# Gathered rows in a spread order, and a new order of statistics, squares and second-layer groups

**Profile.** How to read it: one execution, slowest core, us unless ns; L and a number is a source line. 1 busy time by engine, 2 the same in 40 slices (tenths; PEclk the granted TensorE clock), 3 DMA queues, 4 the chain that set the end, 5 groups by cost and what they waited for, 6 DMA issues and landing times.

```text
span 246.4 us, 3941 instructions; the slowest of 8 cores (237.8 to 246.4 us)
## 1 busy us (share of the span) xinstructions
PE 163.0 (66%) x1508; PEld 80.9 (33%) x1508; DVE 159.4 (65%) x388; ACT 111.9 (45%) x145; POOL 41.6 (17%) x48
## 2 busy tenths in 40 slices
PE   0030049997105668996999998575999999689200
PEld 0020025542002224341545643142646544236100
DVE  3978752747984269999738779936387787427300
ACT  2020001994700138577757795465144666546300
POOL 8933700000640011121110001611000000000000
PEclk9999999999955999999999999979799999899955
DMA  5999999994999997598999998999997468597996
GB/s 82 286 320 347 305 311 327 336 325 190 308 299 331 317 337 252 208 305 296 266 312 345 303 321 249 318 310 316 304 345 249 165 151 248 202 257 251 308 332 197
DMA packets 13267, 69.15 MB, mean 281 GB/s; under 512 B 3032, under 2 KB 3160, under 8 KB 13248
## 3 DMA queue, kind: packets, MB, share of 16 engines
q1 hardware_dynamic: 9056, 51.63, 66.2%
q0 software_dynamic: 4032, 17.27, 21.6%
q10 hardware_dynamic: 160, 0.00, 0.0%
HBM read 51.63 MB, written 25.69 MB: 314 GB/s over the span
## 4 chain that ended last, share of the span: by engine, by line
DMA 40%; PE 33%; DVE 8%; issue 4%; ACT 3%; SPq 2%; POOL 2%; another core or an unknown queue 1%; POOLq 0%
DMA shifted<-in_x,index 20%; DMA pairs<-in_x 14%; PE slot L748 10%; PE l_slot L723 10%; PE slot L703 9%; DMA out<-pairs 6%; DVE pairs L617 4%; DVE bn L515 2%; POOL shifted L381 2%; ACT pairs L408 2%; PE slot L723 2%; SPq L319 1%; ACT square_out L397 1%; PE l_slot L724 1%
## 5 line engine op out<-in xcount | busy, mean ns | idle before, releaser
L748 PE MATMUL slot<-pairs,w_plain 64*64 64x448 f32 x200 | 89.0, 573 | 8.2 <-DVE pairs L617 6.7
L749 PE MATMUL slot<-pairs,w_plain 64*64 64x448 f32 x200 | 89.1, 574 | 0.0
L703 PE MATMUL slot<-shifted,w_swapped 64*64 64x448 f32 x200 | 86.3, 556 | 3.1 <-remote 3.0
L704 PE MATMUL slot<-shifted,w_swapped 64*64 64x448 f32 x200 | 86.8, 558 | 0.0
L723 PE MATMUL l_slot<-pairs,w_scaled 64*64 64x448 f32 x200 | 79.1, 568 | 0.7 <-ACT pairs L408 0.7
L724 PE MATMUL l_slot<-pairs,w_scaled 64*64 64x448 f32 x200 | 79.0, 568 | 0.0
L515 DVE BATCH_NORM_STATS2 bn<-pairs 128x6 f32<-128x448 f32 x112 | 61.8, 612 | 5.7 <-DMA pairs<-in_x 5.7
L397 ACT ACTIVATE square_out<-pairs,shift_guess 128x1792 bf16<-128x1792 f32 (+1 forms) x32 | 51.2, 1599 | 25.2 <-DVE pairs L617 24.2
L617 DVE TENSOR_SCALAR_CACHE_REDUCE pairs<-slot,bias 128x896 f32<-128x896 f32 x39 | 44.7, 1145 | 26.0 <-PE slot L704 25.8
L381 POOL DMA_INDIRECT shifted<-in_x,index x28 | 28.0, 998 | 128.0 <-PE slot L704 58.2
L408 ACT ACTIVATE pairs<-l_slot,bias 128x896 f32<-128x896 f32 x39 | 37.8, 994 | 13.7 <-PE l_slot L724 13.7
(11 more groups left out here) (97 smaller groups left out, 163.5 us busy)
## 6 DMA issues: line engine op xcount, KB each, us to landing
pairs<-in_x SPq DMA_DIRECT2D x28, 896.0 KB, 17.0
out<-pairs SPq DMA_DIRECT2D x28, 448.0 KB, 6.6
out<-pairs SPq DMA_DIRECT2D x12, 896.0 KB, 7.4
out<-pairs SPq DMA_DIRECT2D x8, 224.0 KB, 4.8
shifted<-in_x,index POOLq DMA_INDIRECT x28, 24.4
params<-in_parameters SPq DMA_DIRECT2D x2, 119.5 KB, 3.5
offs<-in_offsets ACTq DMA_DIRECT2D x2, 0.5 KB, 2.6
```

The source lines that it names most:

```text
L703: nc.tensor.matmul(into[HIGH, :], weight[LOW, :], piece[LOW, :], start=False, stop=True)
L704: ins = nc.tensor.matmul(into[LOW, :], weight[HIGH, :], piece[HIGH, :], start=False, stop=True)
L748: nc.tensor.matmul(into[LOW, :], weight[LOW, :], piece[LOW, :], start=True, stop=False)
L749: ins = nc.tensor.matmul(into[HIGH, :], weight[HIGH, :], piece[HIGH, :], start=True, stop=False)
```

**Old kernel.**

| | before |
|---|---|
| median of 3 runs (range) | 250.56 us (249.04 to 250.82) |
| profiled execution, its own time | 248.16 us |
| its span, slowest core (all cores) | 246.4 us (237.8 to 246.4) |
| TensorE matmul busy | 163.0 us, 66% |
| VectorE busy | 159.4 us, 65% |
| ScalarE busy | 111.9 us, 45% |
| GpSimd busy | 41.6 us, 17% |
| DMA moved | 69.15 MB, mean 281 GB/s |
| share of the chain that ended last | DMA 40%, PE 33%, DVE 8% |

**Task.**

```python
# x: (64, 64, 112, 112) f32; _gn normalises over 32 groups of 2 channels and all pixels
# offsets[c] = (dh, dw), a = floor(6c/64) for c < 32, else floor(6 - 6c/64), angle = 2 pi c / 8
# dh = round(a cos(angle)), dw = round(a sin(angle))
# layer 0: each channel of the normalised image is shifted by its offset (zeros outside), then mixed
x = x + einsum('bchw,co->bohw', sampled(_gn(x)), weight) + bias
# layer 1: a sparse mixture of channels (8 taps for each output channel)
x = x + einsum('oc,bchw->bohw', w_full, _gn(x))
```

**Modification.** The rows of `shifted` are put in a spread order: row 32q + 4e + b holds channel 32q + 8b + e (with q = 0 or 1 in an image, e from 0 to 7, b from 0 to 3). Start indices, offsets, masks, the swapped weights and the swapped means follow that order; two small matmuls bring offsets and weights into it at the start. The second chain of pair 0 is moved from behind pair 1's first groups to the end of pair 0. All seven duos of pair 0 go behind pair 1's groups, and pair 2 has five behind it in place of seven. The next pair's statistics stand behind even groups only, ScalarE evacuates one group more in pair 2, and its squares come after its evacuations.

```diff
-DUOS_AFTER = [(0,) * 7, (0, 0, 1, 1, 1, 1, 1), (1,) * 7, (1,) * 7]
-STATS_AFTER = [(0, 0, 0, 4, 0, 0, 4, 0, 4, 0, 4, 0, 4, 0), (1, 2, 2, 3, 2, 3, 3, 3, 3, 3, 3, 0, 0, 0),
-               (0, 0, 1, 2, 2, 2, 3, 3, 3, 4, 4, 4, 0, 0), (0,) * 14]
+DUOS_AFTER = [(0,) * 7, (1,) * 7, (0, 0, 1, 1, 1, 1, 1), (1,) * 7]
+STATS_AFTER = [(0, 0, 0, 4, 0, 0, 4, 0, 4, 0, 4, 0, 4, 0), (5, 0, 5, 0, 4, 0, 5, 0, 4, 0, 5, 0, 0, 0),
+               (2, 0, 4, 0, 4, 0, 6, 0, 6, 0, 6, 0, 0, 0), (0,) * 14]
-GROUPS_BY_SCALAR = [(1, 3, 5, 7, 9, 11, 13), (1, 3, 7, 11), (3, 7, 11), ()]
+GROUPS_BY_SCALAR = [(1, 3, 5, 7, 9, 11, 13), (1, 3, 7, 11), (1, 3, 7, 11), ()]
+QUADRANT, SPREAD = 32, 8
+SPREAD_STEP = QUADRANT // SPREAD
...
-        chains = [("x", 0)]
-        for n in range(1, PAIRS):
+        chains = [("x", 0), ("x1", 0), ("x", 1)]
+        for n in range(2, PAIRS):
...
# GpSimd
-            nc.gpsimd.iota(start[:], [[CHUNK, CHUNKS]], base=HALO, channel_multiplier=PLANE)
+            nc.gpsimd.iota(row[:], [[0, 1]], base=0, channel_multiplier=1)
+            nc.gpsimd.iota(start[:], [[CHUNK, CHUNKS]], base=HALO, channel_multiplier=0)
...
# ScalarE, group g of pair n
                     if g == 0 and n > 1:
                         square(n - 1, GROUPS - 1, GROUPS)
-                    elif g == GROUPS - 1:
-                        square(n, g - 1, g)
-                    elif g > 0 and g % CHUNK_GROUPS == 0:
-                        square(n, g - CHUNK_GROUPS, g)
...
                     if n > 0 and by_scalar(n * GROUPS + g):
                         layer0(n * GROUPS + g)
+                    late = 1 if 0 < n < PAIRS - 1 else 0
+                    if g >= CHUNK_GROUPS and g % CHUNK_GROUPS == late:
+                        square(n, at - CHUNK_GROUPS, at)
+                    if g == GROUPS - 1:
+                        square(n, g - 1, g)
                 if n == 0:
                     square(0, GROUPS - 1, GROUPS)
+                    x1_root(0)
                     x_root(1)
...
# VectorE, after the groups of pair 0
-                    next_pieces(1, taken, PIECES)
+                    next_pieces(1, taken, PIECES - 6)
+                    x1_moments(0)
+                    next_pieces(1, PIECES - 6, PIECES - 4)
+                    x1_variance(0)
+                    next_pieces(1, PIECES - 4, PIECES - 2)
+                    dve.wait_ge(w1_taken, 1)
+                    x1_weights(0)
+                    next_pieces(1, PIECES - 2, PIECES)
+                    x1_bias(0)
                     x_variance(1)
-                    dve.wait_ge(w1_taken, 1)
                     x_weights(1)
...
# TensorE
-                nc.tensor.matmul(bank[others, SWAPPED_STATS:SWAPPED_STATS + 3], group_mean[rows, :],
+                nc.tensor.matmul(bank[others, SWAPPED_STATS:SWAPPED_STATS + 3], spread_mean[rows, :],
...
+            for rows in (LOW, HIGH):
+                nc.tensor.matmul(slots[1][rows, 0, 0:C], spread[rows, :], params[rows, W0_ROW:W0_ROW + C],
+                                 start=True, stop=True)
+                ins = nc.tensor.matmul(slots[1][rows, 1, 0:2], spread[rows, :], offs_f[rows, 0, :], start=True, stop=True)
...
                 if n == 0:
+                    x1_group_stats(0)
+                    x1_mean_product(0)
                     x_group_stats(1)
```

More of the change, by code:

```diff
@@ L103, in build @@
         group_mean = sb("group_mean", [P, C])
+        spread_mean = sb("spread_mean", [P, C])
+        spread = sb("spread", [P, C])
         group_share = sb("group_share", [P, C])
@@ L124, in build @@
         offs = sb("offs", [P, 2], i32)
-        offs_f = sb("offs_f", [P, 2])
-        flat_shift = sb("flat_shift", [P, 1])
-        unmoved = sb("unmoved", [P, 1])
+        offs_f = sb("offs_f", [P, 2, 2])
+        flat_shift = sb("flat_shift", [P, 2])
+        unmoved = sb("unmoved", [P, 2])
+        row = sb("row", [P, 1], i32)
+        row_parts = sb("row_parts", [P, 3], i32)
+        row_channel = sb("row_channel", [P, 2])
         to_other = sb("to_other", [P, 1])
@@ L141, in build @@
         params_loaded, offsets_loaded = sem("params_loaded"), sem("offsets_loaded")
+        spread_ready, spread_done = sem("spread_ready"), sem("spread_done")
         matrices_ready, w1_spread, w1_placed = sem("matrices_ready"), sem("w1_spread"), sem("w1_placed")
@@ L242, in x_turns @@
             return [("stats", x_chain(n)), ("mean", x_chain(n))]
-        turns = x_turns(0) + x_turns(1)
+        turns = x_turns(0) + [("stats", x1_chain(0)), ("mean", x1_chain(0))] + x_turns(1)
         for n in range(1, PAIRS):
             for g in range(GROUPS):
-                if g == 2:
+                if n > 1 and g == 2:
                     turns.append(("stats", x1_chain(n - 1)))
-                if g == 4:
+                if n > 1 and g == 4:
                     turns.append(("mean", x1_chain(n - 1)))
@@ L363, in _ @@
         def _(pool):
-            nc.gpsimd.iota(start[:], [[CHUNK, CHUNKS]], base=HALO, channel_multiplier=PLANE).then_inc(starts_ready, 1)
+            nc.gpsimd.iota(row[:], [[0, 1]], base=0, channel_multiplier=1).then_inc(starts_ready, 1)
+            nc.gpsimd.iota(start[:], [[CHUNK, CHUNKS]], base=HALO, channel_multiplier=0).then_inc(starts_ready, 1)
             for j in range(CHUNKS):
@@ L439, in _ @@
                         layer0(g)
-                    if g == 2 and n > 0:
+                    if g == 2 and n > 1:
                         x1_root(n - 1)
@@ L484, in _ @@
             V.memset(x1_sums[:, :, 1, SQUARES:], 0.0)
-            dve.wait_ge(offsets_loaded, 32)
-            then(V.tensor_copy(offs_f[:], offs[:]))
-            then(V.scalar_tensor_tensor(flat_shift[:], offs_f[:, 0:1], float(W), offs_f[:, 1:2], ALU.mult, ALU.add))
+            dve.wait_ge(starts_ready, 1)
+            V.tensor_scalar(row_parts[:, 0:1], row[:], SPREAD_STEP - 1, None, ALU.bitwise_and)
+            V.tensor_scalar(row_parts[:, 1:2], row[:], P - QUADRANT, None, ALU.bitwise_and)
@@ new lines, in _ @@
+            then(V.tensor_scalar(row_parts[:, 2:3], row[:], QUADRANT - SPREAD_STEP, None, ALU.bitwise_and))
+            then(V.scalar_tensor_tensor(row_channel[:, 0:1], row_parts[:, 0:1], float(SPREAD), row_parts[:, 1:2],
+                                        ALU.mult, ALU.add))
+            then(V.scalar_tensor_tensor(row_channel[:, 1:2], row_parts[:, 2:3], 1 / SPREAD_STEP, row_channel[:, 0:1],
+                                        ALU.mult, ALU.add))
+            V.scalar_tensor_tensor(to_other[:], row_channel[:, 1:2], float(PLANE), to_other[:], ALU.mult, ALU.add)
@@ new lines, in in_spread_order, with by_rows @@
+            def in_spread_order(t):
+                return t.rearrange("p (q b e) -> p q e b", q=C // QUADRANT, e=SPREAD)
+            def by_rows(t):
+                return t[:].rearrange("p (q e b) -> p q e b", q=C // QUADRANT, e=SPREAD)
+            dve.wait_ge(params_loaded, 32)
+            V.tensor_scalar(by_rows(spread), in_spread_order(params[:, IDENTITY:IDENTITY + P:HALVES]), 1.0, None, ALU.mult)
+            dve.wait_ge(offsets_loaded, 32)
+            V.tensor_copy(offs_f[:, 0, :], offs[:]).then_inc(spread_ready, 1)
@@ new lines, in _ @@
+            V.tensor_scalar(identity[:], params[:, IDENTITY:IDENTITY + P:HALVES], 1.0, None, ALU.mult)
+            V.tensor_scalar(group_mean[:], params[:, SAME_GROUP:SAME_GROUP + P:HALVES], 1 / HALVES, None, ALU.mult)
+            V.tensor_scalar(by_rows(spread_mean), in_spread_order(params[:, SAME_GROUP:SAME_GROUP + P:HALVES]),
+                            1 / HALVES, None, ALU.mult)
+            V.tensor_scalar(group_share[:], params[:, SAME_GROUP:SAME_GROUP + P:HALVES], 1 / (HALVES * PLANE), None,
+                            ALU.mult).then_inc(matrices_ready, 1)
@@ L488, in _ @@
+            dve.wait_ge(spread_done, 1)
+            then(V.tensor_copy(offs_f[:, 1, :], slots[1][:, 1, 0:2]))
+            then(V.scalar_tensor_tensor(flat_shift[:], offs_f[:, :, 0], float(W), offs_f[:, :, 1], ALU.mult, ALU.add))
             then(V.tensor_scalar(unmoved[:], flat_shift[:], 0.0, None, ALU.is_equal))
-            then(V.scalar_tensor_tensor(gather_shift[:], unmoved[:], SKIPPED, flat_shift[:], ALU.mult, ALU.add))
+            then(V.scalar_tensor_tensor(gather_shift[:], unmoved[:, 1:2], SKIPPED, flat_shift[:, 1:2],
+                                        ALU.mult, ALU.add))
@@ L490, in _ @@
             then(V.tensor_tensor(gather_shift[:], gather_shift[:], to_other[:], ALU.add))
-            dve.wait_ge(starts_ready, 1)
+            dve.wait_ge(starts_ready, 2)
             for n in range(PAIRS):
@@ L494, in _ @@
                                 ALU.add, ALU.add).then_inc(index_ready, 1)
[L496 to L500, removed]
             for side in range(2):
@@ L505, in _ @@
                     past, op = ((0.0, ALU.is_lt), (float(PAD - 1), ALU.is_gt))[side]
[L506 to L510, removed]
```

(18 more changed lines are left out.)

**Estimate beforehand.** The gathers were taken to bound the kernel where the change acts. The terms 2 + 4 + 2.5 - 1, near 7.5 us, gave a predicted 243 us, from 236 to 249 us.

**Outcome.** Change in run time: -3.0%.

The changed kernel takes 242.61 us, the median of 4 runs (241.36 to 252.49), beside 249.8 us for the kernel before (4 runs, 248.84 to 250.82). The ratio is 0.9695, with a 95% interval of 0.9619 to 0.9771. Ratios here leave out runs in which one die was slower at a lower clock, as in that of 252.49 us, or which lay over 1.5% above the fastest, so they differ a little from the quotients of the medians, which are of all runs.

The account below looks back on a forecast made before the run.

Parts of the forecast that it names:

- a mean DMA share of 0.49: At 58 to 62 us, before a gather lands: some engines still have gather packets while others are done.
- an engine serves a run of consecutive rows: Assumed for the gathers: the fullest run of eight carries eight rows in channel order, six in the spread order.
- The gap between landings: Pair 1's gathers land about 5.3 us apart; the spread order should cut each gap to about 4.0 us.
- The second idle stretch: At 95 to 100 us, mean DMA share 0.59, also read as some engines done; 2 us idle, partly recoverable.
- the second layer's new place: All of pair 0's second layer in pair 1 fills TensorE's waits and frees pair 3's buffer earlier; within 2.5 us.
- 2 us from pair 0: Pair 0's gathers, and pair 2's loads waiting for them, end some 2 us earlier, the idle share at 58 us.
- a cost of 1 us for the second normalisation chain: Pair 0's second normalisation chain now stands before pair 1 begins, costing about 1 us after overlap.
- 4 us for the gaps: Over the three gather gaps of pair 1, the spread order takes 4 us off the path.
- 2.5 us for the rest: Pair 0's second layer moved into pair 1, with the calmer order of squares and statistics, gains 2.5 us.
- 1.5 us net: The schedule's terms: 2.5 us gained from second layer, squares and statistics, less 1 us for pair 0's early second chain.
- The way to the other side: Engines take rows in another order, one is crowded, gaps grow a quarter or more: about 255 us; slower has chance 0.11.

**Why the prediction was right, and where a step of it missed.**

**The main cause.** The gain is the balance of the gathers over the core's 16 DMA engines: with the rows in channel order some engines have 8 gathered rows to fetch, with the spread order none has more than 6. With the old schedule and only the row order changed the kernel took 242.16 us beside 247.04 us for the kernel before on that chip (ratio 0.9757, 0.9618 to 0.9896). With the new schedule and the rows in channel order it took 246.82 us (0.9971, 0.9914 to 1.0028). The whole change has 0.9695, and 0.973 on another chip. The predicted 243 us met a measured 242.61 us.

**The mechanism was read rightly in pair 0.** The prediction took a mean DMA share of 0.49, ahead of a gather that was waited for, as engines that are done beside engines that are not. At 54 to 58 us the share was 0.54 to 0.82 over the cores before and is 0.99 to 1.02 after, with the same 13,267 packets and 69.15 MB. In every kernel that was run it followed the row order. So did the end of pair 0: VectorE's last evacuation started at 62.2 to 64.8 us with a crowded engine and at 58.1 to 61.7 us without, under either schedule.

**The step that failed: "an engine serves a run of consecutive rows".** It doesn't, where a run is eight rows. An order with 5 or 6 gathered rows in every run of eight left the share at 0.49 to 0.66 and the time at 244.33 us (0.9939). An order with runs of eight full rows kept the share at 0.98 to 1.01 and took 239.61 us (0.9606). What fits all four orders is that an engine serves two runs of four rows, 32 apart. This is read from shares and times, as the profile doesn't name a packet's engine. The miss cost nothing in the sum, by luck: in this case both counts fall from 8 rows on the fullest engine to 6. A spread planned by the wrong count, as the order with even eights, would have lost most of the gain.

**The gap between landings was mis-sized.** The prediction let it fall with the fullest engine's rows, from 5.3 to 4.0 us. With the order alone changed, two gaps between landings that VectorE waited for measured 4.61 and 4.77 us, where it had been 5.34 and 5.45 us. In the kernel before, the share was 0.99 to 1.01 from 76 to 88 us, while the gathers of the first of these gaps were waited for. So there was no idle DMA time to take out of that gap, which the prediction overlooked. What sets the new one isn't tested.

**The second idle stretch was only in part the imbalance's.** The prediction read a share of 0.59 at 95 to 100 us as a sign of the imbalance too. But no core waited for a gather there, and from 88 to 108 us the share rose from between 0.69 and 0.77 to between 0.83 and 0.94 with the order alone, and to between 0.91 and 0.96 with the schedule alone. That the second layer's new place would fill idle DMA time came true, but without the balance it gave no time (246.82 us against 247.04 us).

**Pair 0 gave more than forecast, and the boundary took much of it back.** Forecast were 2 us from pair 0, the idle share of one 4 us stretch. Its last evacuation by VectorE came 4.5 us earlier (64.69 to 60.17 us on the slowest cores, and as much in the mean); the stretch before it, with a share of 0.71, had been idle in part too. Forecast was a cost of 1 us for the second normalisation chain placed at the boundary. From pair 0's last evacuation to pair 1's bias it took 12.9 us on every core before. It takes 14.7 us on cores 4 to 7, 1.8 us more, since the chain's own operations now stand among the statistics. On cores 0 to 3 it takes 15.4 to 16.5 us. There VectorE waits another 1.2 to 2.2 us ahead of the second chain's bias; on three of them the profile names the releaser only as "remote", and the cause stays open. In pair 1 the mean lead grew from 2.1 to 6.4 us, 4.3 us against the forecast 4 us for the gaps and 2.5 us for the rest. The errors nearly cancel, which is luck too: 2 + 4 + 2.5 - 1 was 7.5 us and the slowest core's span fell by 6.8 us.

**The schedule was overrated.** Forecast was 1.5 us net for duos, statistics and squares less the early chain. Alone it measured 0.7 us by the ratio, with zero inside its interval. Which of its parts pay and which cost isn't settled.

**The way to the other side** was an order that crowds an engine. It is real as a mechanism, since the order that gave four engines of an image 8 gathered rows of 8 lost most of the gain. But the kernel before already had two such engines, so by that count no order could crowd one further, and this one stayed under the kernel before and far from the 255 us named.

**What to carry to other kernels.**

Read the mean DMA share in the stretch just ahead of a landing that is waited for. If it is well under 1, some engines may be done while others aren't, and the same bytes in another partition order can be faster. A low share alone doesn't show it: with the rows spread and the old schedule, the stretch at 92 to 96 us still had 0.52 to 0.86. Change the order alone and see whether the share and the landing move. When a gather skips rows, count the gathered rows of each engine by partitions 4e to 4e + 3 and 4e + 32 to 4e + 35 in either half, and spread the skipped rows over those sets. Here spreading them took the share at 54 to 58 us from 0.54 to 0.82 up to 0.99 to 1.02. Where the share is 1.0 there is no idle DMA time left to gain. Change the order before scheduling around the wait: here the schedule by itself could not be told from nothing (0.9914 to 1.0028).

**What the runs showed that had not been expected.**

A gather's DMA engine serves two groups of four partitions, not eight in a row: moving rows between these sets, with no byte changed, moved the DMA share at 54 to 58 us between 0.49 and 1.03 and the ratio to the kernel before between 0.9971 and 0.9606. The shares before differ by core in this stretch (0.54 to 0.82) and the balanced ones hardly do (0.99 to 1.02).

Filling idle DMA time is not the same as saving time. The new schedule in channel order raised the share at 95 to 100 us from between 0.47 and 0.68 to between 0.85 and 0.98, and the kernel took as long as before (0.9971, 0.9914 to 1.0028).
